# First layer: the value products are summed over the heads by TensorE with the identity

**Profiler page.** One profiled execution on the slowest core, in us unless ns is written; L12 is line 12 of the kernel. 1 busy time (PEld: TensorE's weight loads), 2 busy tenths in 40 slices (PEclk: granted clock), 3 DMA queues, 4 the chain that ended last, 5 costly groups with the idle time before them and its releaser, 6 DMA issues.

```text
span 7792.4 us, 103887 instructions
## 1 busy us (share of the span) xinstructions
PE 5440.1 (70%) x41986; PEld 3695.7 (47%) x41986; DVE 4763.1 (61%) x9808; ACT 2695.2 (35%) x4476; POOL 1701.3 (22%) x1996
## 2 busy tenths in 40 slices
PE   1788637886478864788647886478864788647886
PEld 0456424564245642456424564245542455424554
DVE  6773577735776457764577645775457754577544
ACT  0334323343233432334323343133431344313443
POOL 3220142201422014210142101421014210142101
PEclk9899768997689986899868998689976899868997
DMA  2000000000000000000000000000000000000000
GB/s 82 1 1 1 2 2 1 1 1 2 2 1 1 1 2 2 1 1 1 1 3 1 1 1 1 3 1 1 1 1 2 1 1 1 3 1 1 1 1 2
DMA packets 20098, 26.56 MB, mean 3 GB/s; under 512 B 4256, under 2 KB 16416, under 8 KB 19360
## 3 DMA queue, kind: packets, MB, share of 16 engines
q1 hardware_dynamic: 19616, 19.90, 0.8%
HBM read 17.80 MB, written 2.10 MB: 3 GB/s over the span
## 4 chain that ended last, share of the span: by engine, by line
PE 53%; DVE 30%; ACT 9%; POOL 4%; issue 3%; SPq 0%; DVEq 0%; DMA 0%; POOLq 0%; ACTq 0%
PE psum L441 6%; PE psum L1492 6%; PE psum L1510 6%; PE psum L1116 4%; PE psum L1037 3%; ACT arena L726 3%; PE psum L831 3%; DVE maxima L935 3%; PE psum L423 3%; PE psum L1080 2%; PE psum L1147 2%; POOL rstd L378 2%; PE psum L855 2%; DVE arena L1273 2%; PE psum L772 2%
## 5 line engine op out<-in xcount | busy, mean ns | idle before, releaser
L377 POOL TENSOR_SCALAR rstd<-mv 128x2 f32<-128x2 f32 (+2 forms) x448 | 101.6, 227 | 5092.5 <-DVE mv L364 3228.3
L423 PE MATMUL psum<-ident,tok 128*128 128x128 f32 x416 | 104.9, 341 | 826.8 <-DVE tok L533 521.8
L935 DVE TENSOR_REDUCE maxima<-psum 128x4 f32<-128x1024 f32 (+1 forms) x512 | 572.4, 1151 | 113.1 <-PE psum L806 109.3
L726 ACT ACTIVATE arena<-psum 128x1024 f32<-128x1024 f32 (+1 forms) x512 | 495.2, 971 | 380.7 <-PE psum L863 379.1
L1273 DVE RECIPROCAL arena<-psum 128x256 f32<-128x256 f32 x256 | 449.5, 1756 | 223.1 <-PE psum L1116 219.6
L1492 PE MATMUL psum<-arena,L1f_w 128*128 128x256 f32 x2048 | 531.4, 383 | 0.0
L1037 PE MATMUL psum<-L0f_wqkv,arena 128*128 128x512 f32 x768 | 472.4, 736 | 70.5 <-DVE arena L1246 53.8
L1510 PE MATMUL psum<-arena,L1f_w 128*128 128x256 f32 x2048 | 521.3, 379 | 0.0
L1531 ACT ACTIVATE arena<-psum 128x512 f32<-128x512 f32 x512 | 305.4, 596 | 571.1 <-PE psum L1510 571.0
L423 PEld LDWEIGHTS psum<-ident,tok 128*128 128x128 f32 x416 | 51.6, 162 | 899.9 <-DVE tok L533 531.0
L378 POOL TENSOR_TENSOR rstd<-rstd,minus_half 128x2 f32<-128x2 f32 (+3 forms) x464 | 448.4, 966 | 38.7
(11 more groups left out here) (380 smaller groups left out, 12686.3 us busy)
## 6 DMA issues: line engine op xcount, KB each, us to landing
L1f_w<-in_L1f_w SPq DMA_DIRECT2D x2, 2048.0 KB, 10.8
tok<-in_x SPq DMA_DIRECT2D x16, 128.0 KB, 2.2
out<-resid SPq DMA_DIRECT2D x16, 128.0 KB, 1.8
L0f_wqkv<-in_L0f_wqkv SPq DMA_DIRECT2D x2, 768.0 KB, 5.8
L3b_dec<-in_L3b_dec SPq DMA_DIRECT2D x1, 768.0 KB, 7.7
L0f_w<-in_L0f_w SPq DMA_DIRECT2D x2, 341.0 KB, 6.2
L0a_w<-in_L0a_w SPq DMA_DIRECT2D x2, 256.0 KB, 3.2
L0f_wo<-in_L0f_wo SPq DMA_DIRECT2D x2, 256.0 KB, 6.2
```

Of the source, the lines that this page charges most:

```text
L423: last = pe.transpose(psum[s][:, b * BANK + i * P:b * BANK + (i + 1) * P], src(s, i), w["ident"][:])
L726: act.activation(p, src, ACT.Exp, scale=a.scale).then_inc(*sig("exp_done", s).up())
L935: dve.tensor_reduce(maxima[s][:, at:at + 4].rearrange("p (i h) -> p h i", h=2), psum[s][:, first * BANK:(first + 2) * BANK].rearrange("p ( ...
```

**Old kernel.**

| what | value |
|---|---|
| time, median of 3 runs | 7791.5 us (7791.04 to 7796.41) |
| the profiled execution's own time | 7794.22 us |
| its span in the trace | 7792.4 us |
| busy: TensorE, VectorE, ScalarE, GpSimd | 5440.1, 4763.1, 2695.2, 1701.3 us |
| chain that ended last, by engine | TensorE 53%, VectorE 30%, ScalarE 9%, GpSimd 4% |
| granted TensorE clock, mean | 0.843 of full speed |

**Computes.**

```python
D = DM // H // 2                                   # DM = 128, H = 16
...
v = (x @ Wv.T).reshape(b, n, H, 2 * D).transpose(0, 2, 1, 3)
att = jnp.einsum('bnqd,bnkd->bnqk', q, k)          # 32 x 32 for each token
...
att = jax.nn.softmax(att.astype(jnp.float32), axis=-1)
...
att6 = att.reshape(b, n, 2, H, 2, H)
att2 = att6[:, :, 0, :, 0, :] - lam * att6[:, :, 1, :, 1, :]
out = jnp.einsum('bnah,bhnd->bnad', att2, v)       # the sum over h
out = _rmsnorm(out) * (1.0 - LAMBDA_INIT)
out = out.reshape(b, n, d)
return out @ Wo.T + bo
```

**Patch.** The value products are laid out with the head h outermost (`h a d`) instead of innermost (`a d h`), and the values are read in order. TensorE adds eight blocks of 256 columns of them in PSUM by matmuls with the identity, each block being two heads of 128 outputs; VectorE then adds the two halves. `values_ready` is now raised by both VectorE and GpSimd and waited for by TensorE. TensorE has one more stage per tile, and all four turn tables are new, so the order of the two slots' stages differs in other layers too.

The diff, with the longer tables of turns cut to that of GpSimd:

```diff
 TURNS = {
     "gpsimd": (1,
-        "0100110100001110100101110100000100011111111010000000011111111001100010000100011111111010000000011111"
+        "0100111000010111010010110100000100011111111010000000011111111010101010001011000011111010000000011111"
         "11100011101001101001100101001110010101100101100101"),
 ...
@@ -512,16 +512,18 @@
                     dve_done(dve, dve.tensor_tensor(t3, e3[:, 16:32, 16:32],
                                                     sm[:, 16:32].unsqueeze(2).to_broadcast([P, 16, 16]), ALU.mult))
                     done(dve, "att_ready", dve.tensor_tensor(att, att, tmp, ALU.subtract), s)
-                    pv = prod.rearrange("p (a d h) -> p a d h", a=16, d=8)
-                    v = qkv[:, t * 384 + 256:t * 384 + 384].rearrange("p (h d) -> p d h", d=8)
-                    dve_done(dve, dve.tensor_tensor(pv[:, 0:MINE], att.rearrange("p (a h) -> p a h", h=16)[:, 0:MINE].unsqueeze(2)
-                                                    .to_broadcast([P, MINE, 8, 16]),
-                                                    v.unsqueeze(1).to_broadcast([P, MINE, 8, 16]), ALU.mult))
+                    pv = prod.rearrange("p (h a d) -> p a h d", h=16, d=8)
+                    v = qkv[:, t * 384 + 256:t * 384 + 384].rearrange("p (h d) -> p h d", d=8)
+                    dve.tensor_tensor(pv[:, 0:MINE], att.rearrange("p (a h) -> p a h", h=16)[:, 0:MINE].unsqueeze(3)
+                                      .to_broadcast([P, MINE, 16, 8]),
+                                      v.unsqueeze(1).to_broadcast([P, MINE, 16, 8]), ALU.mult)\
+                       .then_inc(*sig("values_ready", s).up())
                 for s in (yield 22 + 18 * t):
                     qkv, prod, sc, ex, att, tmp, oa, mx, sm = L0a_buf(s)
-                    dve.wait_ge(*sig("values_ready", s).next(dve))
+                    dve.wait_ge(*sig("out_ready", s).next(dve))
                     o = oa[:, t * 128:(t + 1) * 128]
-                    done(dve, "products_used", dve.tensor_reduce(o, prod.rearrange("p (o h) -> p o h", h=16), AX, ALU.add), s)
+                    done(dve, "products_used", dve.tensor_reduce(o, bank(s, 1 + t, 256).rearrange("p (two o) -> p o two", two=2),
+                                                                 AX, ALU.add), s)
                     sq = sc[:, 0:128]
                     dve_done(dve, dve.tensor_tensor(sq, o, o, ALU.mult))
                     dve_done(dve, dve.tensor_reduce(mx[:, 0:16], sq.rearrange("p (a d) -> p a d", d=8), AX, ALU.add))
@@ -566,11 +568,11 @@
                     qkv, prod, sc, ex, att, tmp, oa, mx, sm = L0a_buf(s)
                     pool.wait_ge(*sig("att_ready", s).next(pool))
                     pool.wait_ge(*sig("products_used", s).next(pool))
-                    pv = prod.rearrange("p (a d h) -> p a d h", a=16, d=8)
-                    v = qkv[:, t * 384 + 256:t * 384 + 384].rearrange("p (h d) -> p d h", d=8)
-                    pool.tensor_tensor(pv[:, MINE:16], att.rearrange("p (a h) -> p a h", h=16)[:, MINE:16].unsqueeze(2)
-                                       .to_broadcast([P, 16 - MINE, 8, 16]),
-                                       v.unsqueeze(1).to_broadcast([P, 16 - MINE, 8, 16]), ALU.mult)\
+                    pv = prod.rearrange("p (h a d) -> p a h d", h=16, d=8)
+                    v = qkv[:, t * 384 + 256:t * 384 + 384].rearrange("p (h d) -> p h d", d=8)
+                    pool.tensor_tensor(pv[:, MINE:16], att.rearrange("p (a h) -> p a h", h=16)[:, MINE:16].unsqueeze(3)
+                                       .to_broadcast([P, 16 - MINE, 16, 8]),
+                                       v.unsqueeze(1).to_broadcast([P, 16 - MINE, 16, 8]), ALU.mult)\
                         .then_inc(*sig("values_ready", s).up())
                 for s in (yield 22 + 18 * t):
                     pool.wait_ge(*sig("products_used", s).next(pool))
@@ -617,6 +619,13 @@
                 for t in range(TT):
                     last = pe.matmul(bank(s, 1 + t, 384), feat_tile(s, 0, t), w["L0a_wqkv"][:], start=True, stop=True)
                 last.then_inc(*sig("proj_ready", s).up())
+            for t in range(TT):
+                for s in (yield 21 + 18 * t):
+                    prod = L0a_buf(s)[1]
+                    pe.wait_ge(*sig("values_ready", s).next(pe, 2))
+                    for c in range(8):
+                        last = pe.matmul(bank(s, 1 + t, 256), w["ident"][:], prod[:, c * 256:(c + 1) * 256], start=c == 0, stop=c == 7)
+                    last.then_inc(*sig("out_ready", s).up())
             yield from turn_tensor(pe, 46, lambda s, i: tok[s][:, i, :])
             yield from out_tensor(pe, 47, feat_tile, [w["L0a_wo"][:]], row("L0a_bo"), b=1)
             yield from turn_tensor(pe, 51, lambda s, i: tok[s][:, i, :])
```

More of the change, by code:

```diff
@@ L80 @@
     "gpsimd": (1,
-        "0100110100001110100101110100000100011111111010000000011111111001100010000100011111111010000000011111"
+        "0100111000010111010010110100000100011111111010000000011111111010101010001011000011111010000000011111"
         "11100011101001101001100101001110010101100101100101"),
     "scalar": (2,
-        "1001110100100101000100000101110111110100100101111001000011000010111001111101001001011110010110001011"
-        "1100000000010111011110100101010111010100001100000101110111101010010101110101000101000000000111100001"
@@ L86 @@
-        "1001111111000011110011010010010111011011101000000000100001001011111000101110110000000011111000001001"
-        "1010101011111110000001111101111011011101110010001010001100110011001101111010001110100000000111100001"
-        "0111111110000001111000011001111101111110010110100000100000001110000110111111100000111100110100100101"
+        "1001110101000101000100000101110111111000100101111001000011000010111001111110010001111010101101010101"
+        "0101000110100010111001110000010111010100001100000101110111111010000101110101000101000000000111000011"
@@ L89 @@
+        "1010111111000011110011010000110111011011101000000001000100010101111010001111010000000011111000011100"
+        "1010101111111000010111000101111011011011011010001010101010101010101010111101000111000000000111110000"
+        "1111111100000011110001100100111110111110010110100000100000001110000110111110110000111100110100001101"
         "11011011110110100111000110010110100101"),
     "tensor": (2,
-        "0011110000011010001001000101110100101010101001011011010010101110101101010001100010101110010010101010"
@@ L92 @@
[L92 to L96, removed]
@@ L97 @@
-        "1011110101110101110101001100100100000000011011001110110011011011010010100101101011111101010010101011"
-        "1001010100101011100100110101"),
-    "vector": (4,
[L100 to L106, removed]
+        "0011110100010001101000100100010111010011010101000101101101001010111010110101000110001010111001001101"
@@ new lines @@
+        "0101001011011001110011010111010111010101010101000110100010111001001001001010001011001010110101110101"
+        "0001100001010111010011001011010110001011001010110101110110011001000001100000011011001110101011011010"
+        "1100101001011010101010100100010000000000000001000100000100001000110010101111011111101101111111111011"
+        "1011110011101110010100000110001010110101110101011100010110110101010100010110010011000000100100110100"
+        "1100101100110010110011001011001100101101110111111101101111111010001100000100001011001011101010111001"
@@ new lines @@
+        "1001010111101011110011010100110010010000000001101100111010101101101011001010010110101111110101001010"
+        "10111001010100101011100100110101"),
+    "vector": (4,
+        "0000110001111011011011101000000101111101010000110011001100000110110011110010101010011011010001111010"
+        "1100001010001111001010101011011010101101011100010111010101010101010100110011000101110000111100000110"
+        "0011010001111010110000100100111110000111011000110100011110100010100001011100100010101001001001011011"
+        "0000001111111111111111000000011010011100001011010100100011010000100110010000000000000011111111111110"
+        "1110011111111110000000111101101101101010110001000101101001100010001000100101101100000011111111111111"
+        "1100000011010101110001100011010001000100100100100101101100000011111111111111110000001101011100010100"
+        "001110111000110101110100011001110101000110110100"),
```

**After the run.** The kernel now needs 2.5% more time.

The changed kernel takes 7986.28 us (median of 4 runs, 7984.79 to 7989.06), against 7791.27 us for the kernel before: ratio 1.0249, 95% interval 1.0231 to 1.0267. It is 195 us slower. The profiled execution took 7986.41 us, its span is 7984.6 us, at a mean granted clock of 0.841 (before 0.843).

What follows compares the result with a forecast made beforehand. VectorE was taken to set the pace where the change acts, in the first layer. Savings of 60 + 16 us less about 11 us of new waits gave 65 us off 7791.5: 7726 us, range 7685 to 7775.

Steps and rivals of the forecast that it cites:

- The slower outcome: Whole kernel: slower than before, chance 0.08; strongest way there was VectorE waiting at the small sum, about 7875 us.
- The rival: Later layers, set in the follow-up runs: TensorE's added products or lower clock slow the kernel; old turns leave 7986 us.
- The step on the value sum: First layer's value steps: smaller sum and in-order products save 60 + 16 us, less about 11 us of new waits.
- The sum: VectorE's sum in each value step: 256 PSUM elements replace 2048, removing 1.87 us in each of 32, 60 us.
- the product: VectorE's part of the value products: reading values in order saves about 0.5 us per step, 16 us in all.
- TensorE's eight products: Added in each value step, 256 columns each: about 7.6 us per step, at most half if the clock rises.
- The waits: VectorE in the value steps: other sample's work mostly fills TensorE's added time, leaving about 11 us of new waits.
- The case against: Value steps: VectorE reaches the small sum 5 us early in all 32; 160 us waiting outweigh 76 us saved, about 7875 us.
- the other sample's work: Value steps: about 33 us of VectorE work per sample mostly fills the chain's lengthening of about 5.7 us, twice per sample.

**Why the prediction was wrong.**

The prediction was that the kernel would become 65 us faster, 7726 us, by taking 76 us from VectorE in the first sublayer (60 from the smaller sum, 16 from the products) and giving about 11 back in new waits. It measured 195 us more, 7986.28 us, outside the range of 7685 to 7775 us. The slower outcome had been given a chance of 0.08, and for another reason than the one that came.

**The main cause is the new turn tables in the third and fourth sublayers, which the prediction put at nothing.** This is the step that failed: it summed the gains and waits of the first sublayer and had no term for the order of turns in the others. The kernel before with only those turns made new took 8036.30 us beside 7820.03 us for the kernel before as it was, on the same chip (ratio 1.0273), and the changed kernel with only those turns put back took 7759.84 us beside the same 7820.03 us (ratio 0.9924). The two runs isolate it from both sides. In the traces the loss stands in the fourth sublayer: 178.6 us a round in the changed kernel, 148.4 us in the kernel before, in each of eight rounds. The diff showed four new tables, and the prediction should have asked of each layer what the new order does. In VectorE's table a stretch of `0101010101010101` stands at the entry to the third and fourth sublayers where the old one had longer runs of one slot.

**How the turns cost time.** The two samples in work are called slots. In the old order slot 1 leaves the third sublayer 20.6 us after slot 0. Slot 0 starts the TensorE projections of the fourth while slot 1 is still in the third, where VectorE has the most to do. In the new order both leave it 1.2 us apart. These are the windows of the changed kernel: the third sublayer, the fourth's first 70 us, its rest. VectorE is busy for 31.73 of the third's 39 us, TensorE for 10.08. (The columns are the stretch and its length in us, then busy us and instructions of TensorE, its weight loads, VectorE, ScalarE and GpSimd, then TensorE's mean granted clock as a share of full speed.)

```profile
2329.00:2368.00 39.00, 10.08 (x29) 7.27 (x28) 31.73 (x92) 11.76 (x18) 2.54 (x6) 0.54 0.00 0
2368.00:2438.00 70.00, 55.56 (x445) 34.92 (x446) 50.82 (x99) 22.86 (x40) 28.73 (x30) 0.89 0.00 1
2438.00:2547.00 109.00, 86.74 (x650) 59.65 (x646) 66.97 (x134) 34.53 (x65) 27.66 (x33) 0.86 0.00 1
```

And these are the answering windows of the kernel before: the third sublayer up to slot 0's end, from there to slot 1's end, the fourth's first 54 us, its rest.

```profile
2282.00:2303.00 21.00, 5.01 (x16) 3.25 (x14) 17.92 (x54) 11.12 (x15) 1.90 (x4) 0.54 0.00 0
2303.00:2324.00 21.00, 11.57 (x22) 4.99 (x22) 17.57 (x46) 6.46 (x10) 8.42 (x11) 0.58 0.00 1
2324.00:2378.00 54.00, 46.54 (x439) 30.46 (x438) 43.06 (x83) 19.46 (x34) 19.41 (x22) 0.99 0.01 1
2378.00:2474.00 96.00, 78.48 (x640) 53.97 (x640) 66.18 (x134) 33.58 (x63) 27.61 (x33) 0.93 0.00 1
```

In the second row TensorE and GpSimd already work on slot 0's fourth sublayer (11.57 and 8.42 us busy) beside VectorE's work of slot 1's third. The changed kernel has 10.08 and 2.54 us in all of its third sublayer; the rest of this work comes after it, and the same piece takes 70 us instead of 54. The Trainium skill, page "Perfetto Trace Analysis", section "Optimization Strategy", says that a kernel whose most-contended engine changes over time may gain by interleaving those regimes. This case agrees: the turns with the lag of 20.6 us, by which one slot's VectorE-heavy stage lies beside the other's TensorE-heavy one, are the faster ones.

Two runs of the changed kernel took the new turns apart. With the old turns put back only at the entry (from the last stages of the second sublayer to about the first third of the fourth) it took 7844.19 us beside 7808.54 us for the kernel before on that chip, ratio 1.0037, and the lag was 20.6 us again. With the old turns put back only in the rest of the fourth it took 7908.30 us beside the same 7808.54 us, ratio 1.0125, and the lag stayed at 1.2 us. By the time of the third and fourth sublayers, beside the changed kernel with all of the old turns there (192.2 us a round), the new entry costs 15.2 us a round (207.4 us) and the new turns in the rest 9.6 us (201.8 us). That the lag is what costs in the entry is argued from the windows: the swap of the entry changed the lag together with all other turns there, and no run changed the lag alone. For the rest the trace shows that VectorE's work is the same (66.97 and 66.18 us); TensorE is busy 8.3 us longer for nearly the same instructions, at a lower clock (0.86 against 0.93), and idle 4.8 us longer. Which of the waits and the clock comes first there was not separated, and stays open.

**The rival, that TensorE's added products or the clock that they leave behind slow the later layers, fell.** With these products in place and the old turns back in the third and fourth sublayers, the fourth sublayer's window ran at a granted clock of 0.96 and took 148 us. Without them and with the new turns there it ran at 0.84 and took 182 us. The clock went with the turns: high where TensorE was busy for 124 of 148 us, lower where it was busy for 146 of 182.

**The step on the value sum was right in direction; its size is open between 32 and 72 us.** With the old turns everywhere but in the first sublayer the new value step took 7748.20 us beside 7820.03 us, ratio 0.9919 (interval 0.9890 to 0.9948): 0.5 to 1.1% faster, where 0.83% (65 us) was forecast for it. Its terms, in VectorE's groups of the whole run of the kernel before and of the changed one (count, then busy us in all, mean ns of one, and the engine's idle us just before them with what ended it):

```profile
L490 DVE TENSOR_REDUCE arena<-arena 128x512 f32<-128x2048 f32 x64 | 145.9, 2280 | 9.3 <-POOL arena L562 8.3
L485 DVE TENSOR_TENSOR arena<-arena 128x1024 f32<-128x1024 f32 x64 | 92.8, 1450 | 8.7 <-ACT arena L588 7.0
L524 DVE TENSOR_REDUCE arena<-arena 128x128 f32<-128x2048 f32 x32 | 73.1, 2284 | 9.2 <-POOL arena L571 8.7
L533 DVE TENSOR_TENSOR tok<-arena,rstd 128x128 f32<-128x128 f32 x32 | 59.8, 1869 | 34.2 <-POOL rstd L378 33.6
L517 DVE TENSOR_TENSOR arena<-arena 128x768 f32<-128x768 f32 x32 | 49.3, 1539 | 1.1
```

```profile
L490 DVE TENSOR_REDUCE arena<-arena 128x512 f32<-128x2048 f32 x64 | 146.3, 2285 | 60.8 <-POOL arena L564 59.9
L485 DVE TENSOR_TENSOR arena<-arena 128x1024 f32<-128x1024 f32 x64 | 131.1, 2049 | 10.7 <-ACT arena L590 8.9
L535 DVE TENSOR_TENSOR tok<-arena,rstd 128x128 f32<-128x128 f32 x32 | 36.7, 1145 | 27.5 <-POOL rstd L378 27.0
L517 DVE TENSOR_TENSOR arena<-arena 128x768 f32<-128x768 f32 x32 | 30.6, 958 | 1.1
L525 DVE TENSOR_REDUCE arena<-psum 128x128 f32<-128x256 f32 x32 | 13.5, 421 | 30.0 <-PE psum L627 29.7
```

The sum fell by 59.6 us (forecast 60) and the product by 18.7 us (16). TensorE's eight products took 5.93 us in the step at 1092.42 us, and 5.8 us in the mean of the 32 steps (185.4 us in all), not the 7.6 us that were taken for a clock of 0.50. The granted clock of that step was 0.62:

```profile
1092.40:1098.40 6.00, 5.93 (x16) 4.53 (x16) 5.86 (x5) 0.00 (x0) 0.00 (x0) 0.62 0.00 0
```

The waits were mis-sized. The small sum waits 30.0 us in all for TensorE instead of 9.2 for GpSimd; that is 21 us more, against 11 forecast. The products of the scores (line 485) take 38 us longer, since the new order issues 24 of the 64 just after GpSimd's value product has begun, and the sums behind them (line 490) wait 51 us longer for GpSimd's share of the score products. In return the last product of a tile (line 533, now 535) lost 23 us of its stretching. In the trace the first sublayer is only 4.0 us a round shorter, 32 us in eight rounds. On the chip of the other runs it took 118.1 us in the kernel before with new turns in the third and fourth sublayers, and 113.5 us in the changed kernel with the old ones there: 4.6 us a round, 37 us. Of the 60 to 72 us that the two kernels with old turns gained beside the kernel before on their chip, the rest is not placed: that kernel took 7820 us there and 7791 us on the chip of the first comparison, and no trace of it was taken on the slower one.

**The case against, VectorE reaching the small sum 5 us early in each of 32 steps, did not happen.** It waited in 8 of the 32, 29.7 us in all. That the other sample's work mostly fills the time of TensorE's products was right.

**What to carry to other kernels.**

Where two streams of work share in-order engines, the table that says whose turn it is is a change of its own: compare it layer by layer, and read the lag between the streams at the end of each layer before and after. Look first at a lag that puts one stream's TensorE-heavy stage beside the other's VectorE-heavy one: here the turns that entered a layer with 20 us of lag instead of 1 were worth 15 to 17 us in each round, more than the 4 to 5 us by which the change of the arithmetic shortened its own layer. When a diff carries such a table, test the arithmetic with the old table outside the layer that it touches; here that turns 2.5% slower into 0.8% faster, each beside the kernel before on the same chip.

**What the runs showed of the hardware.**

Where VectorE and GpSimd each ran a product with two inputs from SBUF, the one that began later bore the cost. The product of line 485 took 1.23 us alone and 3.43 us where it was issued during GpSimd's value product: it starts at 1090.02 and ends at 1093.45 us, 1.08 us after GpSimd's product ended (1092.37 us).

```profile
1089.19 3.18 POOL L573 TENSOR_TENSOR arena<-arena 128x1280 f32<-128x1280 f32 x1 [1.36 <-DVE arena L514]
1090.02 3.43 DVE L485 TENSOR_TENSOR arena<-arena 128x1024 f32<-128x1024 f32 x1
```

The kernel before had a sum with one input there, which took 2.29 us beside GpSimd's product (1058.63 to 1063.42 us) as it does alone:

```profile
1060.16 2.29 DVE L490 TENSOR_REDUCE arena<-arena 128x512 f32<-128x2048 f32 x1
```

The other way round, VectorE's own value product, issued 0.04 us ahead of GpSimd's in 16 of the 32 cases, took 957 to 959 ns in all 32. And 38 of the 64 products of line 485 were issued 0.04 us ahead of GpSimd's share of the same product: they kept their 1.23 us, while GpSimd's took 2.95 us. In the changed kernel:

```profile
1068.91 1.23 DVE L485 TENSOR_TENSOR arena<-arena 128x1024 f32<-128x1024 f32 x1
1068.95 2.95 POOL L564 TENSOR_TENSOR arena<-arena 128x1024 f32<-128x1024 f32 x1 [2.47 <-DVE arena L490]
```

Beside a VectorE sum with one input the same GpSimd product took 1.92 us in the kernel before, at 1063.38 us. The Trainium skill, page "GPSIMD Engine Reference", section "Specifications", states that the SBUF interfaces are shared with VectorE, with contention for VectorE instructions with two SBUF inputs; the trace agrees.

Reading the values in order instead of 8 fp32 elements apart made the same product 1.6 times as fast on VectorE (1540 to 957 ns for 768 elements). On GpSimd (1280 elements) it took 4.76 to 4.81 us before and 3.18 us after where it was issued 0.04 us behind VectorE's, so 1.5 times; where VectorE's had already ended, it took 2.45 us in the changed kernel, and the kernel before has no such case. The order of writing changed as well, and no run read the one layout with the other order of writing, so how much of it is the reading is not shown. The Trainium skill, page "GPSIMD Engine Reference", section "Performance pitfalls for Q7 kernels", puts reads with a step of more than 8 bytes at about 1.5 times the cost per element; the trace's 1.5 for a step of 32 bytes agrees, as far as it comes from the reading.
